# Decoder layer on one core: last stage as straight code, and VectorE's small operations on the counts ahead of the low half of the expert layer's rows

## Chip, cores and metric

One core of one Trainium2 chip runs the whole kernel. The metric is the device time of an execution in microseconds; the median of three runs is given, and one further execution was profiled. PE is TensorE (PEld its weight loads), DVE is VectorE, ACT is ScalarE, POOL is GpSimd, SP is SyncE.

## The reference, cut to what matters

The kernel computes three residual blocks on x of shape (4, 1024, 512). The change touches only the stage that does the second and the third.

```python
x = x + attn(layernorm(x))                    # gated convolution block, stage before
x = x + xattn(layernorm(x), ctx, mask)        # 8 heads, 64 keys, softmax
x = x + ffn(layernorm(x))
...
def ffn(h):                                   # h: 4096 rows of 512
    probs = softmax(h @ Wg, axis=1)           # 8 experts
    best = argmax(probs); mask = one_hot(best)
    gate = sum(probs * mask)
    locations = cumsum(mask, axis=0) - 1      # place of a row in its expert
    mask = mask * (locations < cap)           # cap = 512
    return gate * any(mask) * (h @ We + be)   # all experts share We and be
```

The last line is the reference's dispatch and combine, written short: a row whose place in its expert is 512 or more gets nothing.

## The kernel before, in words

The rows are cut into 32 subtiles of 128. The last stage is a software pipeline over them: in step n, subtile n-2 is at its second layernorm (LN2), n-3 at the transpose of that (T2), n-4 at the scores (S), n-6 at probabilities times values (PV), n-7 at the router and the expert matmul (WE), and n-8 at the weighted update of the row (Y). There are 40 steps: 8 written out, 24 in a loop of three passes with eight steps in its body, and 8 of tail written out. `steps` (lines 1185 to 1194) gives each engine this frame; each engine has its own `step`, and it runs its instructions in the order in which `step` lists them. Between engines there are only semaphores. In the loop the values waited for are worked out from the loop register, outside it they are constants. Matrix products are made from half-precision high and low parts, three matmuls for each chunk (`product3`, lines 70 to 72): ScalarE writes the high half of a transposed operand (`hi_part`, line 1302), VectorE the low half behind it (`lo_part`, line 1422).

What each engine does in one step, in its order, with lines:

- **TensorE** (`b_pe`): transposes of the probabilities and of the normalised rows (T2), line 1220; scores from x2T; transposes T3 of the expert layer's rows; LOC, two small matmuls that count the rows ahead in the same expert (1263, 1264); PV from prT; then the router (weights wg_w) and the expert layer (we_w) from x3T. The router's result R_B and LOC_B lie in one bank, so the router's matmuls wait for kept_done, which kv signals (line 1279).
- **ScalarE** (`b_act`): high halves of prT, x2T and x3T; the second layernorm's rows xn2 (line 1296); eight exponentials (1321); the router's exponentials e8 with their sum den (1329); the third layernorm's rows xn3 (1296).
- **VectorE** (`b_dve`): low half of prT; statistics of the second layernorm (1410 to 1417); low half of x2T; scores sc with the mask (1445); their row minimum mx (1449); low half of x3T (1451, 1422); the small operations on the counts: rden (1454), kv with its accumulator read (1457), gf (1462), gk (1463); the row update y (1468); the residual x2 (1473); statistics of the third layernorm; the router's maximum and one-hot choice (1479 to 1491); ri and rw (1495, 1499).
- **GpSimd** (`b_pool`): mask bias (1356); factors of the second layernorm (1346, 1348); bo added to the row (1368); gbe (1372); gbe added to the row (1377); the running counts seen (1379); factors of the third layernorm; probabilities (1385).
- **SyncE** (`b_sp`): for each of the 32 subtiles the store of the finished row, and in the loop the load of the row that takes its place.

The order at the place of the change is this:

```python
if real(w):
    lo_part(w, t3_hi, x3T[:, (k - WE_AT) % 2], T3_B, t3_lo)
if real(y):
    dve.wait_ge(den_done, y + 1)
...
    dve.wait_ge(loc_done, y + 1)
```

Of the kernel before, what the change touches and what calls it, by code (L numbers as in the profile page):

```python
# [75 lines left out]
def bass_decoder_kernel(  # L76
# [9 lines left out]
    with top:  # L86
# [1098 lines left out]
        def steps(eng, body, loaded=lambda eng: None):  # L1185

            for k in range(BSUBS):
                body(0, k, lambda d: k - d)
            loaded(eng)
            with eng.Fori(1, B) as b:  # L1190
                for k in range(BSUBS):
                    body(b, k, lambda d: b * BSUBS + (k - d))
            for k in range(STEPS_TAIL):
                body(B, k, lambda d: NSUB + k - d)

        def b_sp(sp):
            kn = "(k p) n -> p k n"
            sp.wait_ge(p_evac, ALL_JOBS)
            sp.dma_start(wg_raw[:, :, :], Wg.rearrange(kn, p=P)).then_inc(w_landed["wg"], 16)
            sp.dma_start(be_row[:, :], be.partition_broadcast(P)).then_inc(w_landed["be"], 16)  # L1200

            def step(b, k, j):
                y = j(Y_AT)
                if real(y):
                    sp.wait_ge(yb_done, y + 1)
                    sp.dma_start(out_v[(b - 1) * BSUBS + k], xr[:, k, :]).then_inc(out_stored[k], 16)
                if not isinstance(b, int):
                    sp.wait_ge(out_stored[k], 16 * b)
                    sp.dma_start(xr[:, k, :], x1_dram[b * HALVES + k // SUBS, :, k % SUBS, :])\
                      .then_inc(x1_landed[k], 16)  # L1210


            steps(sp, step, lambda sp: sp.wait_ge(x1_stored, 16 * TILES))
            for n in range(RING):
                sp.wait_ge(out_stored[n], 16 * B)

        def b_pe(pe):
            def transpose4(dst, src, done):
                for c in range(KD):
                    tr = pe.transpose(dst[:, c * P:(c + 1) * P], src[:, c * P:(c + 1) * P], ident[:, :])  # L1220
                tr.then_inc(done, 1)

            def pairs(lhs, rhs, chunks):
                return [(lhs[:, 0, c, :], lhs[:, 1, c, :], rhs[:, 0, c, :], rhs[:, 1, c, :])
                        for c in range(chunks)]

            def batch_of(w, b):
                return w[:, b] if isinstance(b, int) else w[:, bass.ds(b, 1)].rearrange("p b t k n -> p (b t) k n")

            def step(b, k, j):  # L1230
                p, t, s, w, y = j(PV_AT), j(T2_AT), j(S_AT), j(WE_AT), j(Y_AT)
                if real(p):
                    if isinstance(b, int) and p == 0:
                        pe.wait_ge(p_evac, ALL_JOBS)
                    pe.wait_ge(pr_done, p + 1)
                    at_least(pe, pt_lo, p)
                    transpose4(PT_B, ex[:, (k - PV_AT) % 4, :, :].rearrange("p h n -> p (h n)"), pt_tr)
                if fresh(t):
                    pe.wait_ge(xn2_done, t - AHEAD + 1)
                    at_least(pe, t2_lo, t - AHEAD)  # L1240
                    transpose4(T2_B, xn2[:, (k - T2_AT) % 2, :], t2_tr)
                if real(s):
                    sb_ = b if k >= S_AT else b - 1
                    if isinstance(b, int) and s == 0:
                        pe.wait_ge(p_evac, VW_JOB + 9)
                    if fresh(s):
                        pe.wait_ge(t2_lo, s - AHEAD + 1)
                        rows = x2T[:, (k - S_AT) % 2]
                    else:
                        if s == 0:  # L1250
                            xt_all(pe, TILES)
                        rows = xT[:, :, :, s * P:(s + 1) * P]
                    at_least(pe, sc_done, s)
                    product3(pe, S_B[:, :], pairs(rows, batch_of(m_w, sb_), KD)).then_inc(s_done, 1)
                if real(w):
                    pe.wait_ge(xn3_done, w + 1)
                    at_least(pe, t3_lo, w)
                    transpose4(T3_B, xn3[:, (k - WE_AT) % 2, :], t3_tr)
                if real(y):
                    pe.wait_ge(oh_done, y + 1)  # L1260
                    pe.wait_ge(den_done, y + 1)
                    pe.wait_ge(seen_done, y + 1)
                    pe.matmul(LOC_B, tri[:, :], oh[:, (k - Y_AT) % 2, :], start=True, stop=False)  # L1263
                    pe.matmul(LOC_B, ones_b[:, :], seen[:, :], start=False, stop=True)\  # L1264
                      .then_inc(loc_done, 1)
                if real(p):
                    pb_ = b if k >= PV_AT else b - 1
                    pe.wait_ge(pt_lo, p + 1)
                    at_least(pe, x2_done, p)
                    product3(pe, PV_B[:, :], pairs(prT[:, (k - PV_AT) % 2], batch_of(vw_w, pb_), PAIRS))\  # L1270
                        .then_inc(pv_done, 1)
                if real(w):
                    x3 = x3T[:, (k - WE_AT) % 2]
                    if isinstance(b, int) and w == 0:
                        pe.wait_ge(c_lo, 2)
                    pe.wait_ge(t3_lo, w + 1)
                    at_least(pe, eqp_done, w)
                    at_least(pe, den_done, w)
                    at_least(pe, kept_done, w)
                    product3(pe, R_B, pairs(x3, wg_w, KD)).then_inc(r_done, 1)  # L1280
                    at_least(pe, y_done, w)
                    product3(pe, WE_BANK[(k - WE_AT) % 2][:, :], pairs(x3, we_w, KD)).then_inc(we_done, 1)

            steps(pe, step, lambda pe: pe.wait_ge(c_ones, 1))

        def b_act(act):
# [18 lines left out]
            def step(b, k, j):  # L1305
# [24 lines left out]
                                   accum_out=den[:, :]).then_inc(den_done, 1)  # L1330
                if real(p):
                    normalise(p, k % 2, xr[:, (k - PV_AT) % RING, :], xn3, rs3, nb3, nb3_done, t3_tr, xn3_done)
                if isinstance(b, int) and s == 2:
                    split_weights()

            steps(act, step)
# [56 lines left out]
        def b_dve(dve):  # L1393
# [31 lines left out]
            def step(b, k, j):  # L1425
# [3 lines left out]
                if fresh(l):  # L1429
                    slot = (k - LN2_AT) % RING  # L1430
                    lb = b if k >= LN2_AT else b - 1
                    if isinstance(lb, int) and lb == 0:
                        dve.wait_ge(x_landed[1], 16 * (B + 1))
                    else:
                        at_least(dve, x1_landed[slot], 16 * lb)
                    stats(l - AHEAD, k % 2, xr[:, slot, :], bn2, mv2, nm2, va2, bn2_done, mv2_done, nm2_done,
                          va2_done, nb2_done)
                if fresh(t):
                    lo_part(t - AHEAD, t2_hi, x2T[:, (k - T2_AT) % 2], T2_B, t2_lo)
                if real(s):  # L1440
# [6 lines left out]
                                             ALU.mult, ALU.subtract).then_inc(sc_done, 1)  # L1447
                    dve.wait_ge(sc_done, s + 1)
                    dve.tensor_reduce(mx[:, q, :], sc[:, q, :, :], AX.X, ALU.min).then_inc(mx_done, 1)  # L1449
                if real(w):  # L1450
                    lo_part(w, t3_hi, x3T[:, (k - WE_AT) % 2], T3_B, t3_lo)
                if real(y):
                    dve.wait_ge(den_done, y + 1)
                    dve.reciprocal(rden[:, :], den[:, :]).then_inc(rden_done, 1)
                    dve.wait_ge(loc_done, y + 1)

                    dve.scalar_tensor_tensor(kv[:, :], LOC_B, float(CAP), oh[:, (k - Y_AT) % 2, :],  # L1457
                                             ALU.is_le, ALU.mult, accum_out=kept[:, :]).then_inc(kept_done, 1)
                    dve.wait_ge(kept_done, y + 1)
                    dve.wait_ge(rden_done, y + 1)  # L1460
                    dve.wait_ge(seen_done, y + 1)
                    dve.tensor_scalar(gf[:, :], kept[:, :], rden[:, :], None, ALU.mult)  # L1462
                    dve.tensor_scalar(gk[:, :], kept[:, :], rden[:, :], S_SCALE, ALU.mult, ALU.mult)\  # L1463
                       .then_inc(gk_done, 1)
                    dve.wait_ge(we_done, y + 1)
                    dve.wait_ge(gk_done, y + 1)
                    r = xr[:, k, :]
                    dve.scalar_tensor_tensor(r, WE_BANK[(k - Y_AT) % 2][:, :], gk[:, :], r, ALU.mult, ALU.add).then_inc(y_done, 1)
# [24 lines left out]
                if real(s):  # L1493
# [2 lines left out]
                    dve.wait_ge(ri_done, s + 1)  # L1496
                    at_least(dve, pr_done, s - 1)

                    dve.tensor_scalar(rw[:, (k - S_AT) % 2, :], ri[:, :], attends[:, bass.ds(s, 1)], None,
                                      ALU.mult).then_inc(rw_done, 1)  # L1500
                if isinstance(b, int) and s == 2:
                    split_weights()

            steps(dve, step)
# [87 lines left out]
```

## Time and profile before

| what | us |
|---|---|
| median of three runs (1353.1 to 1353.72) | 1353.49 |
| the profiled execution's own time | 1354.81 |
| its span, first to last instruction | 1353.0 |
| TensorE busy in the span | 1285.0 (95%) |
| VectorE busy | 814.5 (60%) |
| ScalarE busy | 573.6 (42%) |
| GpSimd busy | 521.3 (39%) |
| mean granted TensorE clock | 0.985 of full speed |

The last stage fills about the last 320 us of the span. A matmul's end is modelled, and matmuls overlap, so a busy share of TensorE close to 1 does not tell that it works at its peak. "Idle before" is the time that an engine stood still ahead of an instruction; behind the arrow stands what ended it, and "issue" there means that nothing which the profile shows ended it. The granted clock is given as a share of 2.4 GHz; the other level is 1.2 GHz.

### The profile page before, as it was taken

How to read it: one execution, taken by the hardware profiler on the slowest of the kernel's cores; microseconds unless marked ns; L12 is line 12 of the kernel's file. 1: busy time of each engine (PE TensorE's matmuls, PEld its weight loads, DVE VectorE, ACT ScalarE, POOL GpSimd, SP SyncE). 2: the span in 40 equal slices, each digit the busy share in tenths (PEclk: the TensorE clock that was granted, in tenths of full speed). 3: DMA queues.
4: the chain of work that ended last, by engine and by line, in shares of the span. 5: the costliest groups of instructions: out<-in, count | busy, mean ns of one | idle time of the engine just before them, and what ended most of it. 6: DMA issues, size and time to landing. Idle time of an engine off the chain costs nothing. (4 is left out here: it accounts for less than half of the span.)

```text
span 1353.0 us, 20711 instructions
## 1 busy us (share of the span) xinstructions
PE 1285.0 (95%) x7036; PEld 668.9 (49%) x7036; DVE 814.5 (60%) x1981; ACT 573.6 (42%) x1408; POOL 521.3 (39%) x528
## 2 busy tenths in 40 slices
PE   4779999999999999999999999999997998989996
PEld 1335445545545544554554554455543554545553
DVE  4657428535644852743663474284576887877875
ACT  3544314224422431432442343144386665656662
POOL 0314503421430350342243044034215776767764
PEclk9989999999999999999999999999998999999999
DMA  8430110011011011001101101102210121111111
GB/s 292 151 121 1 32 62 1 8 24 63 1 32 63 1 32 64 1 16 42 37 1 32 62 1 32 62 1 80 80 36 1 48 63 48 47 51 59 47 40 40
DMA packets 62576, 63.52 MB, mean 47 GB/s; under 512 B 42512, under 2 KB 43280, under 8 KB 60560
## 3 DMA queue, kind: packets, MB, share of 16 engines
q1 hardware_dynamic: 62480, 62.32, 14.8%
q8 instruction: 51, 0.84, 0.3%
q14 instruction: 45, 0.37, 0.1%
HBM read 36.09 MB, written 16.78 MB: 39 GB/s over the span
## 5 line engine op out<-in xcount | busy, mean ns | idle before, releaser
L70 PE MATMUL bank<-xT,in_w 128*128 128x512 f16 x512 | 195.0, 381 | 16.4 <-DVE in_w L471 16.3
L71 PE MATMUL bank<-xT,in_w 128*128 128x512 f16 x512 | 194.8, 381 | 0.0
L72 PE MATMUL bank<-xT,in_w 128*128 128x512 f16 x512 | 194.8, 380 | 0.0
L1071 POOL TENSOR_TENSOR hsum<-hh 128x512 f32<-128x512 f32 x8 | 10.2, 1274 | 319.1 <-DVE hh L949 319.1
L1071 POOL TENSOR_TENSOR hsum<-hsum,hh 128x512 f32<-128x512 f32 x48 | 61.1, 1273 | 174.3 <-DVE hh L949 174.3
L821 ACT ACTIVATE work<-bank 128x512 f16<-128x512 f32 x64 | 37.3, 583 | 173.4 <-PE bank L72 173.4
L953 DVE SCALAR_TENSOR_TENSOR hT<-hh,hT 128x512 f16<-128x512 f32 x64 | 74.3, 1160 | 44.5 <-ACT hT L843 44.5
L843 ACT ACTIVATE hT<-hh 128x512 f16<-128x512 f32 x64 | 40.3, 630 | 139.3 <-DVE hh L949 139.3
L70 PE MATMUL bank<-hT,conv_fc_w 128*128 128x512 f16 x256 | 97.0, 379 | 0.0
L71 PE MATMUL bank<-hT,conv_fc_w 128*128 128x512 f16 x256 | 97.0, 379 | 0.0
L72 PE MATMUL bank<-hT,conv_fc_w 128*128 128x512 f16 x256 | 97.0, 379 | 0.0
L70 PE MATMUL bank<-out_w,hT 128*128 128x512 f16 x256 | 97.0, 379 | 0.0
L71 PE MATMUL bank<-out_w,hT 128*128 128x512 f16 x256 | 97.0, 379 | 0.0
L72 PE MATMUL bank<-out_w,hT 128*128 128x512 f16 x256 | 97.0, 379 | 0.0
L996 DVE SCALAR_TENSOR_TENSOR xs<-bank,xs 128x512 f32<-128x512 f32 x32 | 22.1, 692 | 120.3 <-PE bank L72 120.3
L1321 ACT ACTIVATE ex<-sc,mx 128x64 f32<-128x64 f32 x256 | 85.3, 335 | 12.0 <-DVE mx L1449 11.9
L70 PEld LDWEIGHTS bank<-xT,in_w 128*128 128x128 f16 x512 | 50.3, 98 | 73.1 <-issue 18.1
L190 ACT ACTIVATE xn<-xs,nb,rs 128x512 f32<-128x512 f32 x36 | 29.1, 808 | 134.7 <-DMA xT<-xn 98.2
L1076 POOL TENSOR_TENSOR qsum<-qsum,sq 128x512 f32<-128x512 f32 x48 | 82.6, 1720 | 0.0
L72 PEld LDWEIGHTS bank<-xT,in_w 128*128 128x128 f16 x512 | 50.3, 98 | 61.0 <-issue 1.1
L71 PEld LDWEIGHTS bank<-xT,in_w 128*128 128x128 f16 x512 | 50.2, 98 | 55.6 <-issue 0.8
L70 PE MATMUL bank<-work,conv_fc_w 128*128 128x257 f16 (+1 forms) x256 | 69.7, 272 | 1.5 <-DVE tails L928 1.5
(253 smaller groups left out, 3269.5 us busy)
## 6 DMA issues: line engine op xcount, KB each, us to landing
xs<-in_x_dram SPq DMA_DIRECT2D x8, 1024.0 KB, 5.2
x_scratch<-xs SPq DMA_DIRECT2D x8, 1024.0 KB, 4.0
out_dram<-xs SPq DMA_DIRECT2D x32, 256.0 KB, 2.0
xs<-x_scratch SPq DMA_DIRECT2D x24, 256.0 KB, 3.0
stage<-in_in_wT_dram SPq DMA_DIRECT2D x3, 1024.0 KB, 13.3
stage<-in_fc_wT_dram SPq DMA_DIRECT2D x2, 1024.0 KB, 9.4
raw<-in_out_wT_dram SPq DMA_DIRECT2D x2, 1024.0 KB, 13.7
raw<-in_cproj_w_dram SPq DMA_DIRECT2D x1, 2048.0 KB, 18.4
```

Of the source, the lines that this page charges most:

```text
L70: pe.matmul(out, l_hi, r_hi, start=start and n == 0, stop=False)
L71: pe.matmul(out, l_hi, r_lo, start=False, stop=False)
L72: mm = pe.matmul(out, l_lo, r_hi, start=False, stop=stop and n == last)
L190: act.activation(xf[:, s % 2, :], xs[:, half, s, :], ACT.Identity, bias=nb[:, s:s + 1], scale=rs[:, s:s + 1]).then_inc(xn_done, 1)
L821: act.activation(cv[:, g % 2, 0:2, HALO:HALO + HALF], bank[0][:, :].rearrange("p (i q) -> p q i", q=2), ACT.Copy, scale=P_SCALE / (W_SCALE ...
L843: act.activation(hT[:, 0, q, :], hh[:, q % 2, :], ACT.Copy, scale=H_SCALE / (P_SCALE * W_SCALE)).then_inc(h_hi, 1)
L953: dve.scalar_tensor_tensor(hT[:, 1, g, :], hh[:, g % 2, :], H_SCALE / (P_SCALE * W_SCALE), hT[:, 0, g, :], ALU.mult, ALU.subtract).then_in ...
L996: dve.scalar_tensor_tensor(xs[:, half, s, :], bank[OUT_BANK[s]][:, :], 1.0 / (H_SCALE * W_SCALE), xs[:, half, s, :], ALU.mult, ALU.add).th ...
L1071: pool.tensor_tensor(hsum[:, :], first_h, hh[:, g % 2, :], ALU.add)\
L1076: pool.tensor_tensor(qsum[:, :], first_q, sq[:, g % 2, :], ALU.add)\
L1321: e = act.activation(ex[:, (k - S_AT) % 4, h, :], sc[:, q, h, :], ACT.Exp, scale=-1.0, bias=mx[:, q, h:h + 1], accum_out=su[:, q, h:h + 1])
```

## The change

`steps` becomes a plain loop of the program that writes the code, so all 40 steps are straight code: the values waited for and the slices of `attends`, `m_w` and `vw_w` are constants. The tests on whether b is an integer go, as it always is one. In VectorE's step, rden, kv, gf and gk with their waits (den, LOC, kept, rden, seen) stand ahead of the low half of x3T, and the row update y with its waits stays behind it.

```diff
-            with eng.Fori(1, B) as b:
+            for b in range(1, B):
                 for k in range(BSUBS):
                     body(b, k, lambda d: b * BSUBS + (k - d))
...
-                if not isinstance(b, int):
+                if 0 < b < B:
                     sp.wait_ge(out_stored[k], 16 * b)
...
             def batch_of(w, b):
-                return w[:, b] if isinstance(b, int) else w[:, bass.ds(b, 1)].rearrange("p b t k n -> p (b t) k n")
+                return w[:, b]
...
-                    if isinstance(lb, int) and lb == 0:
+                    if lb == 0:
                         dve.wait_ge(x_landed[1], 16 * (B + 1))
...
                     dve.tensor_reduce(mx[:, q, :], sc[:, q, :, :], AX.X, ALU.min).then_inc(mx_done, 1)
-                if real(w):
-                    lo_part(w, t3_hi, x3T[:, (k - WE_AT) % 2], T3_B, t3_lo)
                 if real(y):
                     dve.wait_ge(den_done, y + 1)
                     dve.reciprocal(rden[:, :], den[:, :]).then_inc(rden_done, 1)
...
                     dve.tensor_scalar(gk[:, :], kept[:, :], rden[:, :], S_SCALE, ALU.mult, ALU.mult)\
                        .then_inc(gk_done, 1)
+                if real(w):
+                    lo_part(w, t3_hi, x3T[:, (k - WE_AT) % 2], T3_B, t3_lo)
+                if real(y):
                     dve.wait_ge(we_done, y + 1)
                     dve.wait_ge(gk_done, y + 1)
...
-                    dve.tensor_scalar(rw[:, (k - S_AT) % 2, :], ri[:, :], attends[:, bass.ds(s, 1)], None,
+                    dve.tensor_scalar(rw[:, (k - S_AT) % 2, :], ri[:, :], attends[:, s:s + 1], None,
```

## Rows read from the trace of the kernel before

**Rows 1.** Busy time by stretch: length, then busy us of each engine, granted clock, DMA.
```profile
1186.22:1195.94 9.72, 9.59 (x64) 5.18 (x63) 8.16 (x29) 6.31 (x24) 7.51 (x11) 1.00 0.17 55
...
1207.69:1219.37 11.68, 8.59 (x46) 4.20 (x47) 8.24 (x29) 5.77 (x23) 6.67 (x10) 0.85 0.08 31
```

**Rows 2.** Waits from 1040 us on: engine, line, releaser: us, times, longest.
```profile
DVE prT L1422 <- ACT prT L1302: 29.4, 28, 1.6
...
PEld bank L70 <- DVE x3T L1422: 19.4, 24, 3.0
...
PE bank L70 <- DVE kv L1457: 7.3, 6, 2.5
DVE prT L1422 <- issue: 6.0, 2, 3.0
...
DVE mv L1413 <- issue: 2.4, 2, 1.3
...
DVE gk L1463 <- issue: 0.2, 1, 0.2
```

**Rows 3.** VectorE in order of time, one plain step: start us, us, instruction, idle before.
```profile
1176.51 0.69 DVE L1422 SCALAR_TENSOR_TENSOR prT<-bank,prT 128x512 f16<-128x512 f32 x1 [0.93 <-ACT prT L1302]
...
1179.50 0.69 DVE L1449 TENSOR_REDUCE mx<-sc 128x8 f32<-128x512 f32 x1
1180.10 0.68 DVE L1422 SCALAR_TENSOR_TENSOR x3T<-bank,x3T 128x512 f16<-128x512 f32 x1
1180.70 0.15 DVE L1454 RECIPROCAL rden<-den 128x1 f32<-128x1 f32 x1
...
1180.84 0.08 DVE L1457 DVE_READ_ACCUMULATOR kv<-bank,oh 128x1 f32 x1
1180.96 0.21 DVE L1462 TENSOR_SCALAR gf<-kept,rden 128x1 f32<-128x1 f32 x1
1181.09 0.20 DVE L1463 TENSOR_SCALAR gk<-kept,rden 128x1 f32<-128x1 f32 x1
1181.41 0.75 DVE L1468 SCALAR_TENSOR_TENSOR xs<-bank,gk,xs 128x512 f32<-128x512 f32 x1
...
1186.22 0.69 DVE L1422 SCALAR_TENSOR_TENSOR prT<-bank,prT 128x512 f16<-128x512 f32 x1 [0.93 <-ACT prT L1302]
```

**Rows 4.** VectorE in order of time: prT three steps apart around each back edge.
```profile
1113.27 0.69 DVE L1422 SCALAR_TENSOR_TENSOR prT<-bank,prT 128x512 f16<-128x512 f32 x1 [0.93 <-ACT prT L1302]
...
1147.15 0.69 DVE L1422 SCALAR_TENSOR_TENSOR prT<-bank,prT 128x512 f16<-128x512 f32 x1 [1.21 <-ACT prT L1302]
...
1195.94 0.69 DVE L1422 SCALAR_TENSOR_TENSOR prT<-bank,prT 128x512 f16<-128x512 f32 x1 [0.94 <-ACT prT L1302]
...
1229.50 0.69 DVE L1422 SCALAR_TENSOR_TENSOR prT<-bank,prT 128x512 f16<-128x512 f32 x1 [1.21 <-ACT prT L1302]
```

**Rows 5.** TensorE in order of time: LOC in three steps, the router's matmuls in two.
```profile
1149.12 0.17 PE L1264 MATMUL bank<-seen,ones_b 128*128 128x8 bf16 x1
...
1158.55 0.17 PE L1264 MATMUL bank<-seen,ones_b 128*128 128x8 bf16 x1
...
1178.17 0.17 PE L1264 MATMUL bank<-seen,ones_b 128*128 128x8 bf16 x1
...
1181.07 0.17 PE L70 MATMUL bank<-wg_w,x3T 128*128 128x8 f16 x1
...
1342.66 0.17 PE L70 MATMUL bank<-wg_w,x3T 128*128 128x8 f16 x1 [1.61 <-DVE kv L1457]
```

**Rows 6.** ScalarE in order of time, in the next plain step: x3T's high half, then xn2.
```profile
1188.06 0.60 ACT L1302 ACTIVATE x3T<-bank 128x512 f16<-128x512 f32 x1 [1.38 <-PE bank L1220]
1188.92 0.81 ACT L1296 ACTIVATE xn<-xs,nb,rs 128x512 f32<-128x512 f32 x1 [0.27 <-POOL nb L1348]
```

**Rows 7.** GpSimd in order of time: bo added, behind the first edge and in that step.
```profile
1141.23 1.27 POOL L1368 TENSOR_TENSOR xs<-xs,bo_row 128x512 f32<-128x512 f32 x1 [1.55 <-ACT xn L1296]
...
1189.81 1.27 POOL L1368 TENSOR_TENSOR xs<-xs,bo_row 128x512 f32<-128x512 f32 x1 [0.92 <-ACT xn L1296]
```

More of the change, by code:

```diff
@@ L1232, in step @@
                 if real(p):
-                    if isinstance(b, int) and p == 0:
+                    if p == 0:
                         pe.wait_ge(p_evac, ALL_JOBS)
@@ L1243, in step @@
                     sb_ = b if k >= S_AT else b - 1
-                    if isinstance(b, int) and s == 0:
+                    if s == 0:
                         pe.wait_ge(p_evac, VW_JOB + 9)
@@ L1273, in step @@
                     x3 = x3T[:, (k - WE_AT) % 2]
-                    if isinstance(b, int) and w == 0:
+                    if w == 0:
                         pe.wait_ge(c_lo, 2)
@@ L1332, in step @@
                     normalise(p, k % 2, xr[:, (k - PV_AT) % RING, :], xn3, rs3, nb3, nb3_done, t3_tr, xn3_done)
-                if isinstance(b, int) and s == 2:
+                if s == 2:
                     split_weights()
@@ L1497, in step @@
                     at_least(dve, pr_done, s - 1)
-                    dve.tensor_scalar(rw[:, (k - S_AT) % 2, :], ri[:, :], attends[:, bass.ds(s, 1)], None,
+                    dve.tensor_scalar(rw[:, (k - S_AT) % 2, :], ri[:, :], attends[:, s:s + 1], None,
                                       ALU.mult).then_inc(rw_done, 1)
-                if isinstance(b, int) and s == 2:
+                if s == 2:
                     split_weights()
```

## The prediction, made before the changed kernel was run

> **What bounds the kernel now.** I read the busy table by stretch first, then the waits of the last stage, then VectorE's order of time in one step, and last the same step on TensorE, ScalarE and GpSimd. Only the last stage is touched, so only its 40 steps are priced. A step is counted from one low half of the probabilities (prT, line 1422) to the next.
>
> The table [rows 1] is to be read as two kinds of step. In a plain step of 9.72 us every engine keeps its pace; the step behind the second back edge takes 11.68 us, TensorE gets through 46 instructions in it instead of 63, and its granted clock is 0.85: part of that step ran at 1.2 GHz instead of 2.4. The waits [rows 2] say why. VectorE stood still for "issue" (nothing the profile shows) 6.0 us in two pieces ahead of prT and 2.4 us in two pieces at the bn_aggr behind it. Those are two places, the two jumps from step 7 of a pass back to step 0. The loop makes three passes, and its first pass, entered by running straight on, has no such wait. TensorE then waits up to 2.5 us for kv.
>
> In a plain step TensorE is not what sets the pace. When it had a backlog, its steps took 9.43 us, LOC at 1149.12 to LOC at 1158.55 [rows 5]; the plain step is 9.71 or 9.72 [rows 3, 4]. VectorE runs without a hole from prT at 1176.51 to the end of its step and then waits 0.93 us for ScalarE's prT [rows 2, 3], which in turn hangs on what VectorE gave GpSimd and ScalarE before. So the round goes through VectorE, and each step the router's first matmul waits for VectorE: 19.4 us of weight-load idle in 24 steps [rows 2].
>
> **The change, part by part.**
>
> *The loop.* It removes two taken back edges, and the register work of 24 steps. Three steps around the first edge take 1147.15 - 1113.27 = 33.88 us, around the second 1229.50 - 1195.94 = 33.56 us [rows 4]. Three plain steps are 3 x 9.715 = 29.15. So the edges cost 4.73 + 4.41 = 9.1 us, the low clock behind them included. All of it lies on the path: nothing else covers VectorE's standstill, since it feeds every other engine. I take 9.1 off. Bounds: the straight code still has short stops for issue, one of 0.2 us at gk behind the loop [rows 2], and a similar one can come in each group of eight steps; I let the term run from 8.7 to 9.6. The register work costs nothing now: it sits on rw and on waits that VectorE's 0.93 us idle and GpSimd's idle cover, and if that cover went it would be at most some 0.1 us a step, the size of a gap between two of VectorE's short operations [rows 3]. SyncE issues the same 32 stores and 24 loads in the same order, each behind the same waits, now against constants: nothing. In the first two steps of the second batch the new code waits for a load that landed long before: nothing.
>
> *The move.* rden, kv, gf and gk (with kv's accumulator read) go from behind x3T's low half to ahead of it. No instruction is added or taken away. Now [rows 3]: mx at 1179.50, x3T 0.60 later, rden 0.60 later, gk 0.39 after rden, and the expert row update y 0.32 after gk, because y waits for gk's semaphore. From mx to y that is 1.91 us. After: mx to rden 0.60, rden to gk 0.39, gk to x3T 0.13 (taken from gf to gk, the nearest pair of small operations that don't wait), x3T to y 0.60, as x3T to rden now, with gk long done. That is 1.72. VectorE's own round falls by 0.19 to 9.52.
>
> The price is on TensorE. The router's matmuls now wait for kv, 0.74 after x3T began, since they write the bank that kv reads; kv's accumulator read starts at 1180.84, takes 0.08, and the matmul starts 0.15 behind it at 1181.07 [rows 3, 5]. After, kv is early and x3T is last: x3T starts at 1179.50 + 0.60 + 0.39 + 0.13 = 1180.62, ends 0.68 later at 1181.30, and the matmul starts at 1181.45, 0.38 later against VectorE than now. TensorE has 9.715 - 9.43 = 0.285 of spare time in a step, so its phase shifts once and does not fall behind each step, as long as what it delivers has slack.
>
> What it delivers late is T3, the transposes of the expert layer's rows. This makes a round of two steps: router matmul to ScalarE's x3T 1188.06 - 1181.07 = 6.99 [rows 5, 6]; x3T to xn2 on ScalarE about 0.50 (an estimate: x3T takes 0.60 and its successors overlap it by a tenth; today xn2 comes 0.86 later because it waits for GpSimd); xn2 to GpSimd's bo add 1189.81 - 1188.92 = 0.89 [rows 6, 7]; bo to the next prT 5.92, in a step where GpSimd was the late one, 1141.23 to 1147.15 [rows 4, 7]; prT to mx 1179.50 - 1176.51 = 2.99 [rows 3]; mx to the router matmul 1.95 (1181.45 - 1179.50). The sum is 19.24 for two steps, 9.62 for one. GpSimd's own round is prT to bo 1189.81 - 1186.22 = 3.59, plus 5.92, 9.51. So the largest of 9.43, 9.51, 9.52 and 9.62 sets the step: 9.62, a gain of 0.10. Over the 24 steps of the former loop that is 2.3 us. Bounds: if VectorE alone sets it, 9.52, 24 x 0.195 = 4.7; if the new seam costs more than I took, nothing.
>
> One term is open, gk to x3T. The trace has gk starting 0.13 after gf, which itself takes 0.21 [rows 3]: small operations overlap. The Trainium skill, in "VectorE: DVE Perf Modes", section "The DRAIN you can't avoid", says that the next operation does not issue until the pipe is empty. By that rule x3T would start when gk's 0.20 is over, 0.07 later, and the two-step round would be 19.31, the step 9.655, the gain 1.4 instead of 2.3 us. The trace does not agree with it for these sizes, so I stay with 0.13.
>
> The new wait: kv's wait for LOC now has x3T queued behind it, and TensorE behind x3T. LOC ran at 1178.17 and took 0.17 [rows 5], and kv would ask for it at about 1180.17, 0.07 behind rden; 0.38 later it is still done more than a microsecond before. den and seen come from the step before. In the tail, behind the last scores, the router follows PV and not x3T, so the move is covered there. In step 38 there is no PV: the router waits for kv, starting at 1342.66 [rows 5]; after, it goes with x3T, some 0.14 earlier. Against that TensorE enters the tail 0.38 late and VectorE 0.19 early a step. Tail: nothing, within 0.4 either way.
>
> Sum: 9.1 + 2.3 + 0 = 11.4. The profiled execution took 1354.81 us with a span of 1353.0; it would become 1343.4. The median of the runs shown is 1353.49, 1.3 lower, so the forecast is 1342.1.
>
> **The rivals.**
>
> *No gain per step.* If x3T starts as late behind gk as y does now (0.32 instead of 0.13), the two-step round is 19.43, just today's 9.715. Then only the loop pays: 1353.5 - 9.1 = 1344.4. For it: y's 0.32 is a real gap; against: y waits on gk, x3T does not. The skill's rule above lies between, 1343.3. Chance 0.20.
>
> *VectorE alone.* ScalarE's order turns out looser than I think and the step is 9.52: 1353.5 - 9.1 - 4.7 = 1339.7. For it: 0.50 is the only estimate in the round, and bo is late only by fractions. Chance 0.17.
>
> *The standstill moves.* The code's supply, not the jump, is the limit, and straight code of 24 steps stops elsewhere for as long. Then only the step's 2.3 stays: 1351.2, within 0.2% of before. Against it: the first pass ran without a stop. Chance 0.04.
>
> *Slower.* TensorE comes into the one-step round: scores or transposes reach VectorE late, so x3T's whole delay, 0.52, is paid in every one of 24 steps, 12.5 us against the loop's 9.1: 1356.9. It decides once the router's shift of 0.38 exceeds the slack of what TensorE hands on. Against it: in plain steps the only wait listed ahead of VectorE is the one on ScalarE's prT, 28 times, and none on TensorE's scores [rows 2]. Chance 0.04.
>
> **How the numbers follow.** My forecast, 1342.1, has 0.55. A measurement of this kernel can tell about 0.2%, 2.7 us, from no change. All cases but the standstill and the slower one lie beyond that: faster 0.92, same 0.04, slower 0.04. The range goes from the VectorE case with the loop at its best, less some of the tail (1353.5 - 9.6 - 4.7 - 0.2 = 1339.0), to the loop at its worst with no gain per step and the tail against it (1353.5 - 8.7 + 0.4 = 1345.2).
>
> **What would show it.** Right: no idle for issue of over 1 us on VectorE from 1040 us on; no stretch at 1.2 GHz between the start of the stage and its last steps; prT to prT about 9.62; the router's matmuls waiting for x3T and never for kv; x3T on ScalarE followed at once by xn2. Wrong: plain steps still at 9.71 (seam), at 9.52 (VectorE alone), over 9.8 (TensorE in the round), or stops of several us at new places.

## The result, and the profile after

The changed kernel takes 1340.68 us (median, 1340.3 to 1342.69) beside 1353.61 us (1353.1 to 1354.9) of the kernel before: a ratio of 0.9906 with a 95% interval of [0.9889, 0.9923], 12.9 us less. The forecast was 1342.1, the range 1339.0 to 1345.2. The direction and the cause were right; the time is 1.4 us under the forecast, and one term of the sum was too small.

The profiled execution after took 1342.69 us with a span of 1340.8 and a mean granted clock of 0.987 (before 1354.81, 1353.0, 0.985). To see where its 12.2 us come from I cut each span at VectorE's prT of two subtiles, the fourth and the one 25 steps later: before 1054.79 and 1307.67, after 1055.63 and 1295.42. The 25 steps between take 252.88 us before and 239.79 after, 13.09 less. From there to the end of the span it is 45.34 before and 45.36 after. What is left, 0.84 us more, lies ahead of the 25 steps, where the first prT comes 1.57 us later and the three steps behind it are 0.73 us shorter.

First the waits of the last stage from 1040 us on, of the kernel after (engine, line, releaser: us, times, longest).

```profile
DVE prT L1422 <- ACT prT L1302: 33.3, 30, 1.4
...
PEld bank L70 <- DVE x3T L1422: 13.7, 27, 1.5
...
DVE kv L1455 <- PE bank L1264: 4.2, 2, 2.7
...
PE bank L70 <- DVE x3T L1422: 2.0, 4, 1.4
```

Beside [rows 2]: the two lines of VectorE with "issue" ahead of prT and mv, 8.4 us together, are gone, and prT waits for ScalarE in 30 steps instead of 28: the two steps behind the edges have become plain ones. The router's line "PE <- kv" is gone too. Its matmuls now wait for x3T alone, with the longest wait halved (1.5 instead of 3.0). kv itself waits for TensorE's counting matmuls (LOC) in the last two steps only, 1.42 and 2.73 us, where in the kernel before it waited once, 2.0. In the first of these two steps that costs x3T nothing: gk ends at 1329.63, and the high half of x3T, which the low half needs as well, at 1329.65.

VectorE in order of time around the place of the first edge, three steps apart, and then two neighbouring plain steps and one behind the second place.

```profile
1113.19 0.69 DVE L1422 SCALAR_TENSOR_TENSOR prT<-bank,prT 128x512 f16<-128x512 f32 x1 [0.97 <-ACT prT L1302]
...
1142.00 0.69 DVE L1422 SCALAR_TENSOR_TENSOR prT<-bank,prT 128x512 f16<-128x512 f32 x1 [1.04 <-ACT prT L1302]
...
1180.27 0.69 DVE L1422 SCALAR_TENSOR_TENSOR prT<-bank,prT 128x512 f16<-128x512 f32 x1 [1.05 <-ACT prT L1302]
...
1189.88 0.69 DVE L1422 SCALAR_TENSOR_TENSOR prT<-bank,prT 128x512 f16<-128x512 f32 x1 [1.15 <-ACT prT L1302]
...
1199.40 0.69 DVE L1422 SCALAR_TENSOR_TENSOR prT<-bank,prT 128x512 f16<-128x512 f32 x1 [1.05 <-ACT prT L1302]
...
1218.52 0.69 DVE L1422 SCALAR_TENSOR_TENSOR prT<-bank,prT 128x512 f16<-128x512 f32 x1 [1.04 <-ACT prT L1302]
```

Three steps that held an edge took 33.88 us before [rows 4] and take 1142.00 - 1113.19 = 28.81 now. And the steps have two lengths that take turns: 9.61, then 9.52. The table of busy time by stretch shows the same two steps (length, then busy us of each engine, granted clock, DMA).

```profile
1180.27:1189.88 9.61, 9.61 (x64) 5.23 (x63) 8.07 (x29) 6.20 (x24) 7.49 (x12) 1.00 0.19 56
1189.88:1199.40 9.52, 9.51 (x64) 5.10 (x62) 8.07 (x30) 6.20 (x24) 7.29 (x10) 1.00 0.18 55
```

Now the order at the place of the move, VectorE in order of time; it answers to [rows 3].

```profile
1183.26 0.69 DVE L1449 TENSOR_REDUCE mx<-sc 128x8 f32<-128x512 f32 x1
1183.86 0.15 DVE L1452 RECIPROCAL rden<-den 128x1 f32<-128x1 f32 x1
1183.93 0.15 DVE L1455 SCALAR_TENSOR_TENSOR kv<-bank,oh 128x8 f32<-128x8 f32 x1
1184.01 0.08 DVE L1455 DVE_READ_ACCUMULATOR kv<-bank,oh 128x1 f32 x1
1184.12 0.21 DVE L1460 TENSOR_SCALAR gf<-kept,rden 128x1 f32<-128x1 f32 x1
1184.25 0.20 DVE L1461 TENSOR_SCALAR gk<-kept,rden 128x1 f32<-128x1 f32 x1
1184.38 0.68 DVE L1422 SCALAR_TENSOR_TENSOR x3T<-bank,x3T 128x512 f16<-128x512 f32 x1
1184.97 0.74 DVE L1469 SCALAR_TENSOR_TENSOR xs<-bank,gk,xs 128x512 f32<-128x512 f32 x1
```

gk to x3T is 0.13, and mx to y 1184.97 - 1183.26 = 1.71: both as forecast (0.13 and 1.72). The router, ScalarE and GpSimd in the same steps, in order of time:

```profile
1185.11 0.18 PE L70 MATMUL bank<-wg_w,x3T 128*128 128x8 f16 x1
```

```profile
1182.60 0.60 ACT L1302 ACTIVATE x3T<-bank 128x512 f16<-128x512 f32 x1 [1.88 <-PE bank L1220]
1183.10 0.80 ACT L1296 ACTIVATE xn<-xs,nb,rs 128x512 f32<-128x512 f32 x1
...
1192.12 0.60 ACT L1302 ACTIVATE x3T<-bank 128x512 f16<-128x512 f32 x1 [1.78 <-PE bank L1220]
```

```profile
1183.97 1.26 POOL L1368 TENSOR_TENSOR xs<-xs,bo_row 128x512 f32<-128x512 f32 x1 [1.05 <-ACT xn L1296]
```

x3T and xn2 now stand back to back on ScalarE, 0.50 apart, with no wait between them; before, xn2 waited for GpSimd [rows 6]. The router starts 0.05 behind x3T's end (1184.38 + 0.68 = 1185.06).

### The profile page after: what moved, and what is told of

Same layout as the page of the kernel before. It is cut to its first block and busy times, and to the rows that moved or that the text cites. A ratio compares the mean times of both kernels' runs of the same rounds, so it can differ in the third digit from the quotient of the medians.

```text
span 1340.8 us, 20333 instructions
## 1 busy us (share of the span) xinstructions
PE 1283.5 (96%) x7036; PEld 667.1 (50%) x7036; DVE 811.0 (60%) x1981; ACT 571.0 (43%) x1408; POOL 518.8 (39%) x528
```

## The experiments

All kernels below have a median, a ratio to the kernel before with its 95% interval, and two lengths from their profile that are cut as above: the 25 steps and the end. The ratio is to the kernel before in the same series, whose medians are 1353.61 us for the second line, 1354.28 for the next four, 1353.62 for the four behind them and 1353.71 for the last three. There is one profile of each kernel.

| kernel | median us | ratio | 25 steps | end |
|---|---|---|---|---|
| before | 1353.61 | | 252.88 | 45.34 |
| after | 1340.68 | 0.9906 [0.9889, 0.9923] | 239.79 | 45.36 |
| straight code alone | 1345.12 | 0.9937 [0.9923, 0.995] | 243.81 | 45.16 |
| move alone | 1348.49 | 0.9958 [0.9944, 0.9971] | 248.58 | 44.00 |
| VectorE alone straight | 1344.13 | 0.9927 [0.9912, 0.9942] | 243.47 | 45.36 |
| VectorE alone in the loop | 1352.21 | 0.9983 [0.9973, 0.9992] | 252.92 | 43.42 |
| xn2 ahead of x3T on ScalarE | 1339.34 | 0.9894 [0.9878, 0.9911] | 238.68 | 43.68 |
| small operations ahead of mx | 1337.62 | 0.9877 [0.986, 0.9893] | 237.96 | 43.65 |
| both of these | 1337.5 | 0.9878 [0.9861, 0.9894] | 238.07 | 43.66 |
| gf, gk behind x3T | 1340.7 | 0.9901 [0.9885, 0.9918] | 240.55 | 44.94 |
| both, and factors ahead of seen | 1337.23 | 0.9877 [0.986, 0.9893] | 236.25 | 45.62 |
| the same, TensorE kept busy in the tail | 1334.65 | 0.9858 [0.9842, 0.9874] | 236.25 | 43.92 |
| after, VectorE lengthened | 1344.11 | 0.9927 [0.9911, 0.9944] | 243.13 | 45.39 |

### The two parts by themselves

Straight code alone: the changed kernel with x3T's low half back in its old place.

```diff
                     dve.tensor_reduce(mx[:, q, :], sc[:, q, :, :], AX.X, ALU.min).then_inc(mx_done, 1)
+                if real(w):
+                    lo_part(w, t3_hi, x3T[:, (k - WE_AT) % 2], T3_B, t3_lo)
                 if real(y):
                     dve.wait_ge(den_done, y + 1)
...
-                if real(w):
-                    lo_part(w, t3_hi, x3T[:, (k - WE_AT) % 2], T3_B, t3_lo)
```

> The changed kernel with the move undone: straight code, x3T's low half ahead of rden, kv, gf and gk as before. Theory (the two parts add up: the two back edges cost 9.1 us, the move about 0.15 us a step): plain steps stay at 9.71 us, no idle for issue of over 1 us on VectorE in the stage, time 9.1 us under the kernel before, about 1344.5. Rival (the register work of the loop is what made the plain step long, and the move does little): plain steps under 9.65 and a time of 1341 to 1342.

Measured: 1345.12 beside 1354.28 of the kernel before in the same series, 9.16 less. The 25 steps are 252.88 - 243.81 = 9.07 shorter. VectorE's plain steps stay at 9.71 to 9.72, and its waits (engine, line, releaser: us, times, longest) hold one stop for issue, the same 0.2 us at gk as before:

```profile
DVE prT L1422 <- ACT prT L1302: 31.9, 30, 1.4
...
DVE gk L1463 <- issue: 0.2, 1, 0.2
```

So the loop's term is 9.1, as forecast, and the straight code brings no new stop that counts.

Move alone: the kernel before, loop kept, with x3T's low half behind gk.

```diff
-                if real(w):
-                    lo_part(w, t3_hi, x3T[:, (k - WE_AT) % 2], T3_B, t3_lo)
                 if real(y):
                     dve.wait_ge(den_done, y + 1)
...
+                if real(w):
+                    lo_part(w, t3_hi, x3T[:, (k - WE_AT) % 2], T3_B, t3_lo)
+                if real(y):
                     dve.wait_ge(we_done, y + 1)
```

> The kernel before with the move alone: the loop stays. Theory: both back edges stay with standstills of some 3.0 and 1.2 us on VectorE; plain steps inside a pass alternate around 9.57 us; 3 to 4 us under the kernel before, 1349.6 to 1350.6. Rival (register work): plain steps over 9.65, under 2 us gained.

Measured: 1348.49 us, 1.1 below the range that was expected. The 25 steps are 4.30 shorter than before, and they still hold both edges; the end is 1.34 shorter, which the section on the tail takes up. VectorE's waits, and the stretch behind the second edge in the table by stretch:

```profile
DVE prT L1422 <- issue: 5.6, 2, 2.8
...
DVE mv L1413 <- issue: 2.9, 2, 1.8
```

```profile
1203.00:1217.00 14.00, 11.11 (x70) 5.90 (x69) 8.71 (x30) 7.37 (x26) 8.76 (x12) 1.00 0.14 40
```

The stops for issue are about those of [rows 2]. Behind the second edge the clock stays at 1.00 here, where it was 0.85 before [rows 1], so the three steps around it take 31.86 us instead of 33.56; around the first they take 34.22 instead of 33.88. The two parts add up: straight code 9.07, then the move 243.81 - 239.79 = 4.02; or the move 4.30, then straight code 248.58 - 239.79 = 8.79. The move is worth 4.0 to 4.3, not 2.3.

### Whose jump it is

The loop's frame got a switch, and one engine's steps or the others' were written out. The order of the work is that of before.

```diff
-            with eng.Fori(1, B) as b:
-                for k in range(BSUBS):
-                    body(b, k, lambda d: b * BSUBS + (k - d))
+            if straight:
+                for b in range(1, B):
+                    for k in range(BSUBS):
+                        body(b, k, lambda d: b * BSUBS + (k - d))
+            else:
+                with eng.Fori(1, B) as b:
+                    for k in range(BSUBS):
+                        body(b, k, lambda d: b * BSUBS + (k - d))
...
-            steps(dve, step)
+            steps(dve, step, straight=True)
```

> The kernel before with straight code for VectorE alone; the four other engines keep the loop and its jumps. Theory (only VectorE stands still at a back edge, since the others are back in time to be covered): as good as all engines straight, 1344.5, plain steps 9.71. Rival (a jump holds each engine, VectorE was merely the last): stops of over 1 us move to another engine, less than half of the 9.1 us is gained, 1349 or more.

> The kernel before with straight code for TensorE, ScalarE, GpSimd and SyncE; VectorE alone keeps the loop. Theory: nothing gained, within 1 us of the kernel before, both standstills of VectorE still there. Rival (the standstill comes from several engines that fetch code at the same moment): VectorE's 3.0 and 1.2 us shrink and 2 us or more are gained.

With VectorE alone straight the 25 steps take 243.47 us, as short as with all engines straight (243.81). With all but VectorE straight they take 252.92, as long as before (252.88), and VectorE's stops are all there:

```profile
DVE prT L1427 <- issue: 5.8, 2, 3.0
...
DVE mv L1418 <- issue: 2.5, 2, 1.3
```

The whole term hangs on VectorE's jump; those of the four other engines cost nothing that can be seen in the 25 steps. That a jump stops VectorE is thus shown; what it waits for there is not. The second kernel is still 2 us under the kernel before, where less than 1 was expected: in its profile the end is 43.42 instead of 45.34 us, of which more below.

### What sets the new step

The forecast took a round of two steps for the limit: router, ScalarE's x3T, xn2, GpSimd's bo, prT, mx, router. The rival was VectorE alone at 9.52. Two kernels take hold of that round at different places. The first puts xn2 ahead of x3T's high half on ScalarE, so that xn2 no longer hangs on T3:

```diff
-                if real(w):
-                    hi_part(w, t3_tr, x3T[:, (k - WE_AT) % 2, 0], T3_B, t3_hi)
...
+                if real(w):
+                    hi_part(w, t3_tr, x3T[:, (k - WE_AT) % 2, 0], T3_B, t3_hi)
```

> The changed kernel with two lines of ScalarE swapped: xn2 ahead of x3T's high half. Theory (a round of two steps over the router, the transposes T3, ScalarE's x3T, xn2 and GpSimd makes every second plain step 9.62 instead of 9.51): with xn2 ahead of x3T that round is cut, x3T's high half ends about 4.02 us into the step, just ahead of VectorE's low half at 4.11, and all plain steps become 9.51; about 1.3 us under the changed kernel. Rival (the two lengths come from VectorE's or GpSimd's own round): the alternation stays, no change of the mean of 9.57. Second rival (x3T's high half comes too late): every step over 9.62.

VectorE's prT in order of time, and ScalarE's two instructions:

```profile
1177.57 0.69 DVE L1422 SCALAR_TENSOR_TENSOR prT<-bank,prT 128x512 f16<-128x512 f32 x1 [1.04 <-ACT prT L1302]
...
1187.08 0.69 DVE L1422 SCALAR_TENSOR_TENSOR prT<-bank,prT 128x512 f16<-128x512 f32 x1 [1.04 <-ACT prT L1302]
...
1196.59 0.69 DVE L1422 SCALAR_TENSOR_TENSOR prT<-bank,prT 128x512 f16<-128x512 f32 x1 [1.04 <-ACT prT L1302]
```

```profile
1170.75 0.82 ACT L1296 ACTIVATE xn<-xs,nb,rs 128x512 f32<-128x512 f32 x1 [2.24 <-POOL nb L1348]
1171.47 0.57 ACT L1302 ACTIVATE x3T<-bank 128x512 f16<-128x512 f32 x1
```

Every plain step is 9.51 now, and the turns of 9.61 and 9.52 are gone: it was the two-step round that made the long ones. The 25 steps are 1.11 us shorter than in the changed kernel.

The second moves rden, kv, gf and gk once more, between sc and mx.

```diff
-                    dve.wait_ge(sc_done, s + 1)
-                    dve.tensor_reduce(mx[:, q, :], sc[:, q, :, :], AX.X, ALU.min).then_inc(mx_done, 1)
                 if real(y):
                     dve.wait_ge(den_done, y + 1)
...
+                if real(s):
+                    q = (k - S_AT) % 2
+                    dve.wait_ge(sc_done, s + 1)
+                    dve.tensor_reduce(mx[:, q, :], sc[:, q, :, :], AX.X, ALU.min).then_inc(mx_done, 1)
```

> The changed kernel with rden, kv, gf and gk moved up once more, between sc and mx. They hide the wait of mx for sc too (sc to mx is 0.71 us, 0.60 where nothing waits). Theory (two-step round): x3T's low half starts 0.11 us earlier, at 4.00 into the step; the round of two steps falls from 19.12 to 19.01, VectorE's own from 9.52 to 9.41, GpSimd's stays at 9.51: all plain steps 9.51, about 1.3 us under the changed kernel. Rival (the softmax is near the path, mx comes 0.41 later): plain steps 9.6 or more and no gain.

VectorE in order of time:

```profile
1171.48 0.68 DVE L1445 SCALAR_TENSOR_TENSOR sc<-bank,bias 128x512 f32<-128x512 f32 x1
...
1172.59 0.68 DVE L1464 TENSOR_REDUCE mx<-sc 128x8 f32<-128x512 f32 x1
1173.18 0.68 DVE L1422 SCALAR_TENSOR_TENSOR x3T<-bank,x3T 128x512 f16<-128x512 f32 x1
1173.78 0.74 DVE L1471 SCALAR_TENSOR_TENSOR xs<-bank,gk,xs 128x512 f32<-128x512 f32 x1
```

From sc to y it is 2.30 us. In the changed kernel sc starts at 1182.55, so there it is 2.42. The order also hides mx's wait for sc (mx 0.71 behind sc in the changed kernel, where large operations that don't wait follow each other in 0.60). The plain steps are 9.49 and 9.51 in turn, 19.00 for two, where the expectation has 19.01 for the two-step round. The 25 steps are 1.83 us shorter than in the changed kernel; the median is 3.1 shorter and not 1.3, and the end in the profile 1.7 shorter, so part of that is the tail. Both edits together:

> Both edits together on the changed kernel: xn2 ahead of x3T on ScalarE, and the small operations between sc and mx. Theory: GpSimd's own round (statistics, xn2, bo, gbe, row add, seen, factors, xn3, prT) of 9.51 is what is left, so nothing beyond either edit alone: 9.51 a step. Rival (VectorE alone set the step): TensorE's 9.43 or VectorE's 9.41 to 9.43, another 2 us less.

They give 238.07 in the 25 steps, no less than 237.96 of the second alone. So with VectorE's and the two-step round both cut, something else stands at 9.50. GpSimd's own round was 9.51 by the prediction's rows, and it can be cut by itself: the factors of the third layernorm, which ScalarE waits for, ahead of the counts seen.

```diff
-                    pool.wait_ge(loc_done, y + 1)
-                    pool.tensor_tensor(seen[:, :], seen[:, :], oh[:, (k - Y_AT) % 2, :], ALU.add).then_inc(seen_done, 1)
...
+                if real(y):
+                    pool.wait_ge(loc_done, y + 1)
+                    pool.tensor_tensor(seen[:, :], seen[:, :], oh[:, (k - Y_AT) % 2, :], ALU.add).then_inc(seen_done, 1)
```

> The kernel with both edits (xn2 first, small operations ahead of mx) and on GpSimd the factors of the third layernorm ahead of the running count seen. Theory: GpSimd's own round of 9.50 us set its plain step; the count is 0.16 us of it, so it falls to 9.34, VectorE's is 9.41, TensorE's 9.43: plain steps 9.43 (TensorE), 25 times 0.07 or 1.7 us less than with both edits alone. Rival (something else holds 9.50): no change.

The 25 steps fall to 236.25, 1.82 less, and VectorE's prT is 9.43 apart, the step that TensorE takes with a backlog [rows 5]. The median hardly moves (1337.23 beside 1337.5), since the end in this profile is 45.62 us and not 43.66:

```profile
1177.32 0.69 DVE L1423 SCALAR_TENSOR_TENSOR prT<-bank,prT 128x512 f16<-128x512 f32 x1 [1.04 <-ACT prT L1302]
...
1186.75 0.69 DVE L1423 SCALAR_TENSOR_TENSOR prT<-bank,prT 128x512 f16<-128x512 f32 x1 [1.04 <-ACT prT L1302]
```

In this kernel the router's first matmul follows the last one of PV by 0.22 us (1181.95 to 1182.17), as those follow each other; in the changed kernel it comes 0.28 behind (1184.83 to 1185.11), when x3T is done. TensorE is thus no longer held up by VectorE. So the two-step round, then GpSimd's and then TensorE's have come up one behind the other. VectorE's round and GpSimd's, 9.52 and 9.51, lie too near each other to be told apart by these three kernels; VectorE's is taken up next.

### What the move hides: a miss

Is it the router that gains, as it no longer waits for kv, or the waits that VectorE no longer stands through? This kernel puts x3T between kv and gf: the router gets x3T as early as can be, and gf and gk stand ahead of y as they did before the change.

```diff
                     dve.wait_ge(den_done, y + 1)
...
+                if real(w):
+                    lo_part(w, t3_hi, x3T[:, (k - WE_AT) % 2], T3_B, t3_lo)
+                if real(y):
                     dve.wait_ge(kept_done, y + 1)
...
-                if real(w):
-                    lo_part(w, t3_hi, x3T[:, (k - WE_AT) % 2], T3_B, t3_lo)
```

> The changed kernel with gf and gk put back behind x3T's low half; rden and kv stay ahead of it. The router's matmuls still don't wait for kv, but y follows gk directly again. Theory (the gain per step is y's wait for gk, 0.32 us, which x3T's low half hides in the changed kernel): VectorE's round is back at 9.71, plain steps 9.71, all of the move's gain gone, about 1344.5. Rival (the gain comes from the router no longer waiting for kv): plain steps stay at about 9.57.

Measured: every plain step 9.59, not 9.71, and 1340.7 us, not 1344.5. The expectation of the theory fell, and the rival's 9.57 was nearer. VectorE in order of time shows why:

```profile
1172.05 0.69 DVE L1449 TENSOR_REDUCE mx<-sc 128x8 f32<-128x512 f32 x1
...
1172.79 0.09 DVE L1455 DVE_READ_ACCUMULATOR kv<-bank,oh 128x1 f32 x1
1172.79 0.69 DVE L1422 SCALAR_TENSOR_TENSOR x3T<-bank,x3T 128x512 f16<-128x512 f32 x1
1173.39 0.20 DVE L1463 TENSOR_SCALAR gf<-kept,rden 128x1 f32<-128x1 f32 x1
1173.51 0.20 DVE L1464 TENSOR_SCALAR gk<-kept,rden 128x1 f32<-128x1 f32 x1
1173.83 0.75 DVE L1469 SCALAR_TENSOR_TENSOR xs<-bank,gk,xs 128x512 f32<-128x512 f32 x1
```

There are two waits among the small operations, not one: gf's for the accumulator read (0.12 [rows 3]) and y's for gk (0.32 here and before). x3T covers the first, and the read itself runs beside it. mx to y is 1.78, 0.13 less than the 1.91 of before, and 9.715 - 0.13 is 9.59: VectorE's round still sets the step here. But the number alone would also fit the router's account. So a last kernel lengthens VectorE's round alone, and leaves the router where the change has it: three spare operations on one column, behind y and ahead of the residual.

```diff
+                    for n in range(3):
+                        dve.tensor_scalar(spare[:, n:n + 1], bn2[:, n:n + 1], 1.0, None, ALU.mult)
                     dve.wait_ge(pv_done, p + 1)
```

> The changed kernel with three useless small operations on VectorE between the row update y and the residual x2, behind everything that TensorE's router waits for; each takes some 0.07 us of VectorE's time. Theory (VectorE's own round of 9.51 is at the limit, and the move's gain is the waits inside it that are now hidden): x2 comes about 0.2 later, plain steps become 9.72, about 3.8 us over the changed kernel. Rival (the gain is that the router's matmuls no longer wait for kv, VectorE has room): plain steps stay at 9.57.

VectorE in order of time, then its next prT:

```profile
1170.96 0.69 DVE L1423 SCALAR_TENSOR_TENSOR prT<-bank,prT 128x512 f16<-128x512 f32 x1 [1.04 <-ACT prT L1303]
...
1175.67 0.74 DVE L1470 SCALAR_TENSOR_TENSOR xs<-bank,gk,xs 128x512 f32<-128x512 f32 x1
1176.33 0.27 DVE L1474 TENSOR_SCALAR spare<-bn 128x1 f32<-128x1 f32 x3
1176.51 0.68 DVE L1477 SCALAR_TENSOR_TENSOR xs<-bank,xs 128x512 f32<-128x512 f32 x1
...
1180.65 0.69 DVE L1423 SCALAR_TENSOR_TENSOR prT<-bank,prT 128x512 f16<-128x512 f32 x1 [1.04 <-ACT prT L1303]
```

The three push the residual back by 1176.51 - 1176.33 = 0.18 us, and the step is 9.69 = 9.51 + 0.18. Counted from VectorE's own round of 9.51, what lies on VectorE between y and the residual is paid in full in each step, though TensorE and the router have nothing more to do; counted from the changed kernel's mean step of 9.565 it is 0.12. This and the kernel before it fit one reading: before the change VectorE's round (9.71) was the limit, and the change shortens it to 9.52, below the two-step round, which then holds each two steps at 19.13.

### The tail

The end took 45.2 to 45.6 us in six of the profiles, with the clock low ahead of TensorE's last expert matmul, and 43.4 to 44.0 in six others, with the clock at 1.00 up to there; one kernel lies between the groups, at 44.94, with the clock low. After the change the table by stretch shows the last steps so:

```profile
1329.00:1332.00 3.00, 1.61 (x19) 0.83 (x17) 2.73 (x11) 0.95 (x3) 1.87 (x2) 0.81 0.00 0
1332.00:1335.00 3.00, 3.00 (x10) 1.10 (x9) 0.53 (x2) 0.00 (x0) 0.59 (x2) 0.62 0.23 87
```

TensorE is idle for 1.39 us, then the router starts, and then the clock falls: ten matmuls in 3 us. The test fills TensorE's two gaps there with spare transposes into a bank that is free by then, in the kernel with the 9.43 step. (The expectation's tail starts one step earlier than the end of the table: its 53.3 and 55.0 us are 43.9 and 45.6 there.)

```diff
+            def keep_busy(n):
+                pe.wait_ge(t2_lo, NSUB - AHEAD)
+                for _ in range(n):
+                    pe.transpose(T2_B[:, 0:P], ident[:, :], ident[:, :])
...
+                if w == NSUB - 1:
+                    keep_busy(7)
...
+                    if w == NSUB - 1:
+                        keep_busy(12)
```

> The kernel with the three edits, and in step 38 TensorE transposes the identity into a free bank 7 and 12 times, in the two stretches of 0.84 and 1.38 us in which it waits for the last xn3 and the last x3T. Theory (the tail is 53.3 us where the clock stays at full speed up to the last expert matmul and about 55.0 where it falls before, by when those two waits happen to lie): the granted clock is 1.00 up to the last expert matmul in this kernel and the tail about 53.3 us; up to 1.7 us off the runs in which it fell. Rival (the clock falls all the same, or the extra transposes hold up the chain): tail of 55 us or more.

The end goes from 45.62 to 43.92 us, and with the filler the last expert matmuls run at full clock. First the kernel without it, then the kernel with it:

```profile
1326.00:1329.00 3.00, 2.84 (x20) 1.37 (x21) 2.15 (x8) 0.36 (x2) 1.91 (x3) 0.68 0.00 0
```

```profile
1323.00:1326.00 3.00, 2.98 (x29) 1.78 (x28) 2.80 (x9) 0.42 (x3) 2.45 (x3) 1.00 0.00 0
```

At 1334.65 us (0.9858 of before) this is the fastest kernel of the study and beats both. It gains 1337.23 - 1334.65 = 2.6 on the one without the filler, and their runs don't overlap (1333.68 to 1335.11 beside 1336.78 to 1338.43). 1.7 of that is the end. The rest is not the filler's doing by anything seen; the profiles also differ by 2.3 us ahead of the 25 steps, which neither kernel changes.

That the filler holds the clock up is not shown. The kernel with both edits has no filler and the same two gaps as the kernel with the 9.43 step, 0.84 and 1.38 us, in the same order; its clock stays at 1.00 up to the last expert matmul and its end is 43.66 us. Four more kernels without filler have ends of 43.4 to 44.0. So the gaps alone don't decide, and one profile with the filler can't tell its work from chance; that the runs of the two kernels don't overlap speaks for it.

## Why the prediction was right, and which term was too small

**The loop: right.** 9.1 forecast, 9.07 measured with that part alone. The reading that VectorE's standstill lies bare on the path was right, and stronger than it was put: it is VectorE's jump alone. The Trainium skill, "Runtime: NRT & Kernel Launch", section "Instruction fetch mechanics", says that a taken branch to a target outside the pages held must fetch it before the engine goes on, and that crossing a boundary in straight code is mostly hidden. The trace agrees for VectorE, with some 3.0 and 1.2 us at each edge and one stop of 0.2 in the kernel with straight code alone. No run shows such a stop for the jumps of the four other engines, or that a fetch is what VectorE waits for.

**The move: right in kind, too small.** 2.3 forecast; 4.0 to 4.3 measured. The plain step is 9.61 and 9.52 in turn, 9.565 in the mean, instead of 9.62. The term that was mis-sized is the two-step round, and in it one piece: mx to the router's matmul, taken at 1.95, is 1183.26 to 1185.11 = 1.85. I had taken the 0.15 us from the end of kv's accumulator read to the matmul as the price of any hand-over from VectorE; behind x3T's end it is 0.05. The other pieces stand in the rows of the kernel after: router to x3T 7.01 (6.99 forecast), x3T to xn2 0.50 (0.50), xn2 to bo 0.87 (0.89), bo to prT 5.91 (5.92), prT to mx 2.99 (2.99). They sum to 19.13 with the 1.85, and two steps of prT are 1199.40 - 1180.27 = 19.13. The sum is no proof, since the times from start to start around any closed chain add up to its steps. What shows the round to be the limit is that its hand-overs have no slack (xn2 starts behind x3T without a wait, the router 0.05 behind x3T's end) and that cutting it on ScalarE alone makes every plain step 9.51. The mechanism was thus the right one.

**How the time came out 1.4 us under the forecast, in part by luck.** 11.4 us were forecast, and the 25 steps gained 13.09, 1.7 more; 0.055 us in each of them are 1.4 of that. Ahead of them 0.84 us were lost, which nothing in the forecast covers. So the profiled execution, 1342.69, lies 0.7 under its forecast of 1343.4. The other 0.7 is that the median now lies 2.0 under the profiled execution, where 1.3 was taken over from the kernel before. The three executions after that were not profiled have a mean clock of 0.989 and the profiled one 0.987; whether their tails ran at the full clock no trace shows.

**Two slips that change nothing.** [rows 1] has 46 matmuls beside 64, or 47 weight loads beside 63, and not 46 beside 63. And the case of a seam of 0.20, with a gain of 1.4 instead of 2.3, comes to 1353.5 - 9.1 - 1.4 = 1343.0 us, not 1343.3.

**The seam and the rule against it.** gk to x3T is 0.13, as taken. x3T starts while gk (0.20 long) still runs, and in the kernel with gf and gk behind x3T it starts in the same hundredth as the accumulator read. The Trainium skill, "VectorE: DVE Perf Modes", section "The DRAIN you can't avoid", adds to its rule that an operation which is not held starts earlier, and the prediction left that out. The trace agrees with the addition here, and not with the 0.20 that the bare rule gives. With the seam at 0.13, the rival "no gain per step" is out.

**VectorE alone** (9.52, 1339.7) was the nearest rival. Every second step is as short as it says, but two steps in a row take the 19.13 of the two-step round and not its 19.04, so it is the round that sets the pace; the mean of 9.565 lies midway between the rival and the forecast. **The standstill moves** and **slower** did not come: there is no stop for issue of over 1 us from 1040 us on, no wait of VectorE for TensorE in the plain steps, and the granted clock is 1.00 from 1055 to 1330 us.

**The tail.** Nothing forecast, +0.02 measured. The router in step 38 now waits 1.39 us for x3T instead of 1.61 for kv [rows 5], 0.22 less (0.14 forecast); the end is as long as before all the same, with the clock low in both. That the two ends agree so well is luck as well: in the profiles in which the clock stayed up the end was 1.4 to 1.9 us shorter.

**What the study itself missed.** The first account of the move, that it is gk's wait which goes, left out the shorter wait for the accumulator read; the kernel with gf and gk behind x3T showed it by a step that was 0.12 shorter than expected.

## What to carry to other kernels

When a stage has several rounds within 2% of each other, write down each with its rows, those over two steps too. After the change, look for slack at each hand-over of the round that should be the limit, and cut the rounds one by one: two step lengths in turn pointed to a round over two steps here, and the kernel that cut it confirmed that. Look for a back edge's price on the engine that has no slack; the others' jumps may cost nothing. Small operations that wait for each other were cheaper here ahead of a large one that does not need them, since it covers the hand-over (0.32 us bare, 0.13 covered).

## What was not expected of the hardware

- The same tail costs about 1.7 us more or less, depending on whether TensorE's clock falls before or after its last expert matmul: 45.2 to 45.6 against 43.4 to 44.0 us. Gaps of the same length, 0.84 and 1.38 us, went with either; what decides is open. With spare transposes in the gaps it stayed at 1.00 in the one profile taken.
- At the second edge the clock fell in the kernel before and not in the kernel with the move alone, with stops of about the same length; what decides it there stays open.
- A hand-over from VectorE to TensorE took 0.05 to 0.06 us behind the end of a large operation and 0.15 behind an accumulator read.
- The start of the last stage moves by up to 3 us between kernels that are the same up to there (first prT from 1021.69 to 1024.69 us). No run took this up, and it is why the profiles were compared from the fourth step on.
